# Causal attention on one core: the second transposition of the maxima moved into the next group, the pieces of maxima placed by hand, one step's additions moved from GpSimd to VectorE

## The diff under test

The order within a group is now written out in a table for the first, the steady and the last group of a sequence. T1 of the next group's maxima is no longer the last use of a group: it is made in step 0 of the group that needs it. M (maximum), S (scores) and W (weighted and sums) are placed within each step by the table, and so are T0, the start of the two normalisations on VectorE (N0, N1: one of its four operations behind each following M) and D. D is the addition of step 8's slot, in step 10, which VectorE now does in place of GpSimd, and counts in a semaphore of its own (`a_end`). GpSimd now masks step 8 ahead of step 7's additions, and copies the values for the next group before step 3's mask instead of after it.

```diff
-USES = PIECES[:FIRST + 3] + [("T", 0)] + PIECES[FIRST + 3:] + [("T", 1)]
-NUSE = len(USES)
+NUSE = NPIECE + 2
...
-NADD = 2 * (len(ADDED) - 1)
+NADD = 2 * (len(ADDED) - 2)
...
-def plan(first):
...
+ORDER = {
+    "first": ["S S S T1 S W", "S S S S W", "S S S S W", "M S M S M S M S W", "M S M S M S M S W N0", "M S M S M S M S M W",
+              "T0 M S M S M S M S W", "M S M S M S M S W", "M S M S M S M S M W", "M S M S M S M S W", "M S D M S M S M S W", "M S M S M S M S W"],
+    "mid": ["M M S S S M T1 N1 S W", "M S M S S S M M", "S M S S M S W", "S M S M S S W T0", "S M M N0 S S S W", "S M M S S S M",
+            "M S S S M M S M W", "S M S S M M S W", "M S M S S M S M W M", "M S M S M M S S M W M", "S S M D S M S W", "S M M S S S W"],
+    "last": ["S S S T1 N1 S W", "S S S S W", "S S S S W", "S S S S W", "N0 S S S S W", "S S S S W",
+             "S S S S W", "S S S S W", "S S S S W", "S S S S W", "S D S S S W", "S S S S W"],
+}
+ORDER = {kind: [row.split() for row in rows] for kind, rows in ORDER.items()}
+
+
+def uses(kind):
+
+    pieces, result = list(PIECES), []
+    for token in sum(ORDER[kind], []):
+        if token == "M":
+            result.append(pieces.pop(0))
+        if token in ("T0", "T1"):
+            result.append(("T", int(token[1])))
+    assert kind == "last" or not pieces and sum(u[0] == "P" for u in result[:result.index(("T", 0))]) >= FIRST
     return result
 
 
-IDLE = 600
+USES = {kind: uses(kind) for kind in ORDER}
+USES["start"] = PIECES[:FIRST + 3] + [("T", 0)] + PIECES[FIRST + 3:]
+
+
+def use_bank(k):
+
+    return M_BANKS[LAST_BANK if k == NUSE - 1 else k % 3]
+
+
+def use_free(kind, k):
+
+    return {NUSE - 1: NUSE - 2 + 3, 0: 3 if kind == "start" else 1, 1: 3}.get(k, k + 1)
+
+
...
 def program(...):
...
                     for n in range(4):
+                        if n == 3 and not first:
+                            gate(o_ps, gi * 2)
+                        if n == 3 and not last:
+                            values(g + 1, 1 - u)
...
-                        gate(o_ps, gi * 2)
-                    if not last:
-                        values(g + 1, 1 - u)
-                    for n in (5, 6, 7):
+                    for n in (5, 6):
                         for x in range(2):
                             added(gi, n, x)
                     masked(gi, 8)
-                    masked(gi, 9)
-                    gate(e_mask, gi * len(DIAG) + DIAG.index(8) + 1)
-                    added(gi, 8, 0)
-                    masked(gi, 10)
-                    added(gi, 8, 1)
-                    masked(gi, 11)
+                    for x in range(2):
+                        added(gi, 7, x)
+                    for n in (9, 10, 11):
+                        masked(gi, n)
                     split_attn(g, 0)
...
-                            if n >= 7 and j % 2 == 0:
+                            if 7 <= n < 11 and j % 2 == 0:
                                 gate(a_set, gi * NADD + 2 * max(n - 8, 0) + j // 2 + 1)
+                            if n == 11 and j % 2 == 0:
+                                gate(a_end, gi * 2 + j // 2 + 1)
                             act.wait_ge(st_ps, i + 1)
...
+                def added(gi):
+
+                    gate(e_mask, gi * len(DIAG) + DIAG.index(8) + 1)
+                    for x in range(2):
+                        heads = slice(2 * x, 2 * x + 2)
+                        gate(a_set, gi * NADD + NADD - 1 + x)
+                        v.tensor_tensor(acc[:, heads, :], acc[:, heads, :], work[:, 8 % 3, heads, :], ALU.add).then_inc(a_end, 1)
...
+                def group(g, u, kind="mid"):
+                    k, norm = 0, []
                     for n in range(NSTEP):
...
+                        for token in ORDER[kind][n]:
+                            if token in ("M", "T0", "T1"):
+                                maximum(kind, g, u, k)
+                                k += 1
+                            if token == "M" and norm:
+                                normalise_attn(*norm.pop(0))
+                            if token in ("N0", "N1"):
+                                norm = [(g - int(token[1]), int(token[1]), step) for step in range(4)]
+                            if token == "D":
+                                added(b * NKV + g)
+                        if n in (1, 5, 11):
+                            while norm:
+                                normalise_attn(*norm.pop(0))
...
+                        x = use[1]
+                        pe.wait_ge(m_neg, (b * NKV + g + 1 - x) * 2 + x + 1)
+                        pe.wait_ge(mx_rd, uses_done + use_free(kind, k))
+                        nc.tensor.transpose(bank[0:MROWS, 0:P], negm[:, u if x else 1 - u, x, :], ident[:]).then_inc(m_ps, 1)
...
-                    pe.wait_ge(a_set, gi * NADD + NADD)
+                    pe.wait_ge(a_end, gi * 2 + 2)
...
+                def group(g, u, own, half, kind="mid"):
+
+                    k = 0
                     for n in range(NSTEP):
...
+                        j = 0
+                        for token in ORDER[kind][n]:
+                            if token in ("M", "T0", "T1"):
+                                maximum(kind, g, u, k, half)
+                                k += 1
+                            if token == "S":
+                                scores(g, u, n, own, j)
+                                j += 1
+                            if token == "W":
+                                gathered(g, u, n, kind == "first")
```

More of the change, by code:

```diff
@@ L54 @@
 NPIECE = len(PIECES)
-USES = PIECES[:FIRST + 3] + [("T", 0)] + PIECES[FIRST + 3:] + [("T", 1)]
-NUSE = len(USES)
+NUSE = NPIECE + 2
 LAST_BANK = 1
[L60 to L67, removed]
 MROWS = 4 * GQ
-def before(k):
-    return sum(u[0] == "P" for u in USES[:k])
 WEIGHTED = [[-2, -1], [], [0], [1], [2, 3], [], [4], [5], [6], [7], [8], [9]]
 ADDED = [4, 5, 6, 7, 8]
-NADD = 2 * (len(ADDED) - 1)
+NADD = 2 * (len(ADDED) - 2)
 SUM_FIRST, SUM_END = 9, NSTEP - 1
@@ L89, in sums_of, with before @@
     return m not in ADDED
-def pe_ns(n):
-    w = step_range(n)[1]
-    return (2 if sums_of(n % NSTEP) else 1) * w * 4 / 2.4
-def plan(first):
[L101 to L119, removed]
-    return result
-IDLE = 600
+ORDER = {
[6 rows of a table added]
+}
[8 more added lines that the diff above has]
+    assert kind == "last" or not pieces and sum(u[0] == "P" for u in result[:result.index(("T", 0))]) >= FIRST
+    return result
+USES = {kind: uses(kind) for kind in ORDER}
[4 more added lines that the diff above has]
+    return {NUSE - 1: NUSE - 2 + 3, 0: 3 if kind == "start" else 1, 1: 3}.get(k, k + 1)
+def before(kind, k):
+    return sum(u[0] == "P" for u in USES[kind][:k])
 LAST = [(2, t) for t in range(3)] + [(x, t + 3 * (3 - x)) for t in range(T - 3) for x in (3, 2)] + [(3, t) for t in range(T - 3, T)]
@@ L139, in step_range @@
     return q0, H * (qh + 1) - q0
-PLAN = {first: plan(first) for first in (False, True)}
-START = [[], []] + [list(range(NUSE * n // 10, NUSE * (n + 1) // 10)) for n in range(10)]
+START = [[], []] + [list(range((NUSE - 1) * n // 10, (NUSE - 1) * (n + 1) // 10)) for n in range(10)]
 def program(nc, ids, mask1, mask0, table_w, table_a1, table_a23, chunks, down, cos, sin, perm_up, perm_down, out):
@@ L285, in program @@
         a_set = sem("a_set")
+        a_end = sem("a_end")
         vg_set = sem("vg_set")
@@ L340, in load_group, with max_rows @@
                                  qk_dram[half, bass.ds(g * HD, HD), cols]).then_inc(qk_in[u][x], 16)
-            def max_rows(gi, u, x):
-                gate(mx_rd, gi * NUSE + USES.index(("T", x)) + 1 + 3)
+            def max_rows(b, g, u, x, kind):
+                gi = b * NKV + g
+                uses_done = b * NKV * NUSE if kind == "start" else (gi - 1 + x) * NUSE + NUSE - 1
+                gate(mx_rd, uses_done + USES[kind].index(("T", x)) + 1 + 3)
                 sp.dma_start(m_dram[0, u, x, :, :], f32(m_hi[:, x, :])).then_inc(m_st, 16)
@@ L381, in _ @@
                         load_chunk(b, m + 10, m % 2)
-                max_rows(b * NKV, 0, 0)
+                max_rows(b, 0, 0, 0, "start")
                 gate(p_ps, (b + 1) * (2 * MT))
@@ L389, in _, with group @@
                     gate(p_out[hf], (b + 1) * (MT * 32) + 32)
-                max_rows(b * NKV, 0, 1)
-                def group(g, u, ahead=True):
+                def group(g, u, kind="mid", ahead=True):
                     gi = b * NKV + g
-                    max_rows(gi + 1, 1 - u, 0)
+                    max_rows(b, g, u, 1, kind)
+                    max_rows(b, g + 1, 1 - u, 0, kind)
                     if ahead:
@@ L401, in group @@
                         load_group(b, g + 2, u, 1)
[L402 to L406, removed]
+                group(0, 0, kind="first")
+                with sp.Fori(0, 2) as gg:
+                    group(gg * 2 + 1, 1)
+                    group(gg * 2 + 2, 0)
+                group(5, 1)
```

(93 more changed lines are left out.)

4 lines of the change are left out of this document (2 added, 2 removed).

## What the kernel has to compute

```python
# 4 sequences of 1024 tokens; NH, NKV, HD = 32, 8, 32; all float32
q = rope((x @ Wq.T)...); k = rope((x @ Wk.T)...); v = (x @ Wv.T)...
logits = jnp.einsum('bhqd,bhkd->bhqk', q, k) * scale
logits = jnp.where(causal, logits, jnp.finfo(logits.dtype).min)
attn = jax.nn.softmax(logits, axis=-1)
out = jnp.einsum('bhqk,bhkd->bhqd', attn, v)
return out.reshape(b, s, NH * HD) @ Wo.T
```

## The kernel as it stood

| | before |
|---|---|
| median of 3 runs | 3182.4 us |
| the profiled execution | 3190.29 us, span 3188.6 us |
| busy: TensorE, VectorE, GpSimd, ScalarE | 2829.8, 1603.9, 1422.8, 1094.0 us |
| mean granted TensorE clock | 0.937 |
| one steady group (471.5 to 515.0 us), busy: TensorE, VectorE, GpSimd, ScalarE | 40.5, 28.4, 25.7, 20.9 us of 43.5 |

### One profiled run, no edit

The page is one execution under the profiler, slowest core; times in us unless marked ns, Lnnn a source line. Parts: engine busy times, 40 slices in busy tenths (PEclk is TensorE's granted clock), DMA queues, the critical chain, the costliest instruction groups (busy, mean ns, idle before and its releaser), DMA issues.

```text
span 3188.6 us, 61126 instructions
## 1 busy us (share of the span) xinstructions
PE 2829.8 (89%) x18158; PEld 1988.8 (62%) x18158; DVE 1603.9 (50%) x3002; ACT 1094.0 (34%) x2141; POOL 1422.8 (45%) x1026
## 2 busy tenths in 40 slices
PE   6998999888799999997988999999798899998978
PEld 5875555584777555567577755547658765554865
DVE  4465666151646666614164666651425565664142
ACT  2214445314211444432421244442242124445133
POOL 4324665505232556651523255564142326656424
PEclk9998999998999999998999989999899998999989
DMA  4242221137523212124643412111563432121257
GB/s 140 80 130 66 52 51 26 61 106 234 193 97 119 69 40 51 26 67 140 225 165 118 124 42 49 39 35 59 171 235 124 137 105 53 39 51 27 67 178 254
DMA packets 194111, 322.61 MB, mean 101 GB/s; under 512 B 19089, under 2 KB 103057, under 8 KB 193361
## 3 DMA queue, kind: packets, MB, share of 16 engines
q1 hardware_dynamic: 172560, 245.49, 25.8%
q0 software_dynamic: 21312, 74.20, 6.9%
HBM read 209.51 MB, written 110.10 MB: 100 GB/s over the span
## 4 chain that ended last, share of the span: by engine, by line
PE 68%; issue 10%; DVE 9%; POOL 5%; DMA 4%; ACT 3%; DVEq 1%; SPq 0%; POOLq 0%; ACTq 0%
PE ps L1249 11%; PE ps L1106 10%; PE ps L1124 9%; PE ps L1180 8%; PE ps L1163 8%; PE ps L1189 4%; PE ps L1286 4%; PE ps L1296 4%; POOL trig L539 3%; PE ps L1090 3%; PE ps L1129 2%; DVE mx L914 2%; PE ps L1059 2%; ACT work L703 2%; DVE work L902 1%
## 5 line engine op out<-in xcount | busy, mean ns | idle before, releaser
L914 DVE TENSOR_REDUCE mx<-ps 128x1 f32<-128x512 f32 (+3 forms) x1216 | 757.0, 653 | 455.3 <-PE ps L1129 362.4
L703 ACT ACTIVATE work<-ps 128x512 f32<-128x512 f32 (+3 forms) x1536 | 640.9, 496 | 740.9 <-PE ps L1163 571.3
L1163 PE MATMUL ps<-ring,kst 98*128 98x512 f32 (+3 forms) x1536 | 486.2, 388 | 75.1 <-ACT work L703 64.9
L1124 PE MATMUL ps<-kst,ring 96*128 96x512 f32 (+3 forms) x1536 | 516.7, 391 | 34.0 <-DMA kst<-qk_dram 17.4
L1124 PEld LDWEIGHTS ps<-kst,ring 96*128 96x128 f32 x1536 | 267.9, 195 | 307.2 <-DVE mx L914 184.5
L539 POOL TENSOR_TENSOR trig<-trig,work 128x1024 f32<-128x1024 f32 x192 | 451.5, 2373 | 2.9 <-ACT work L703 2.9
L1106 PE MATMUL ps<-x_hi,ring 128*128 128x512 f32 x1280 | 410.8, 402 | 21.0 <-POOL attn L512 20.6
L1163 PEld LDWEIGHTS ps<-ring,kst 98*128 98x128 f32 x1536 | 271.6, 194 | 220.4 <-ACT work L703 160.2
L471 POOL TENSOR_TENSOR ring<-raw,ring 128x1024 fp32r<-128x1024 f32 x80 | 189.9, 2383 | 437.2 <-ACT ring L631 437.1
L1249 PE MATMUL ps<-ring,x_hi 128*128 128x256 f32 x2048 | 374.3, 284 | 0.0
L1180 PE MATMUL ps<-work,vg 128*32 128x512 f32 (+3 forms) x3072 | 348.8, 544 | 8.2 <-POOL work L529 7.7
(11 more groups left out here) (108 smaller groups left out, 3519.6 us busy)
## 6 DMA issues: line engine op xcount, KB each, us to landing
raw<-chunks_dram SPq DMA_DIRECT2D x118, 512.0 KB, 3.8
ring<-qk_dram SPq DMA_DIRECT2D x192, 256.0 KB, 4.2
qk_dram<-r_hi SPq DMA_DIRECT2D x80, 256.0 KB, 2.1
qk_dram<-attn SPq DMA_DIRECT2D x80, 256.0 KB, 2.5
y_dram<-x_hi SPq DMA_DIRECT2D x32, 512.0 KB, 3.3
y_dram<-x_lo SPq DMA_DIRECT2D x32, 512.0 KB, 4.7
x_hi<-z_dram SPq DMA_DIRECT2D x16, 1024.0 KB, 9.3
out_dram<-h SPq DMA_DIRECT2D x32, 512.0 KB, 6.5
```

Source lines behind the costliest of these rows:

```text
L703: act.activation(work[:, n % 3, j, 0:w], ps[:, S_BANKS[(GQ * n + j) % 3], 0:w], ACT.Exp, scale=SCALE).then_inc(e_set, 1)
L914: v.tensor_reduce(out=mx[:, u, j:j + heads, qt, kh], in_=bank[:, 0:heads * w].rearrange("p (j n) -> p j n", j=heads), axis=AX_X, op=ALU.ma ...
L1124: last = mm_(bank[:, w * j:w * j + w], ring[0:96, 4 * u + j0 + j, P * qt:P * qt + P], kst[0:96, u, H * kh:H * kh + w], start=True, stop=True)
L1163: mm_(ps[:, S_BANKS[(GQ * n + j) % 3], 0:w], kst[0:98, u, P * kt:P * kt + P], ring[0:98, 4 * u + j, q0:q0 + w], start=True, stop=True).the ...
```

## Forecast, written ahead of the run

TensorE was taken to bound the attention stage, with its gaps at each group's end. Gains of 38.0, 37 and 39 us, 114 us at most, less a third, left about 76 us: 3106 us, range 3065 to 3150.

## Timing with the edit

Change in run time: +1.2%.

The changed kernel took 3224.4 us (median, 3218.1 to 3225.8), against 3181.9 us for the kernel before on the same chip: ratio 1.0122, interval 1.0088 to 1.0157. The prediction, 3106 us in a range of 3065 to 3150, was for the other direction.

The account below looks back on a forecast made before the run.

Parts of the forecast that it names:

- three gains, up to 114 us: At each group's end: transposition's wait 38.0 us, ScalarE's wait 37 us, the clock 39 us; 114 us at most.
- a third off for side effects: Taken off the 114 us for VectorE's two additions, GpSimd's later step 7 additions and rows due sooner; about 76 us remain.
- Two additions of 1.2 us on VectorE, near where it paces the maxima: Side effect: VectorE gets two additions, 1.2 us each, 2.4 us per group, near where it also paces the maxima.
- The second transposition's wait goes, 38 us: At the group's end: moved into the next group's first step, its 1.31 us wait goes nearly whole, 38.0 us in 28.
- A loss of some 1 us in each of the four last groups: Groups with no maxima have the first step's rows due sooner, costing some 1 us in each of four.
- Half of GpSimd's last additions gone shortens ScalarE's wait, 37 us: Step 11: ScalarE's wait for GpSimd's additions shrinks, 1.15 us in each of 32 groups, 37 of the 64.9 us.
- GpSimd's later additions of step 7 would hold up ScalarE: Side effect: with step 8's mask first, step 7's additions end about 1.5 us later and may hold up ScalarE in step 10.
- With both gaps gone the clock should not fall, 39 us: Behind the group's end: without both waits the lower clock goes, 28 times 1.4 us, 39 us.
- The strongest way to the other side: Step 10: VectorE frees no bank of maxima, TensorE stands about 3 us in 28 groups, clock falls; about 3200 us; slower 0.05.

## Review

### Why the prediction was wrong

The prediction took three gains, up to 114 us, and a third off for side effects. The main cause of the slower time is the piece that it had counted among the gains: **the addition of step 8 on VectorE, as one block in step 10**. With it given back to GpSimd, in GpSimd's old order, and the rest of the change kept, the kernel takes 3096.3 us, 2.9% below the kernel before (ratio 0.9711, 0.9681 to 0.974); with it the kernel is 1.2% above.

- **Two additions of 1.2 us on VectorE, near where it paces the maxima, cost part of a third of the gain, 38 us for all side effects: this is the step that failed.** They cost 128 us (3224.4 against 3096.3 us). The size of the work was nearly right (2.87 us for the pair, estimated at 2.4) and VectorE is idle for a third of a group, but the work stood where two pieces of maxima were made and not read, and the last piece of a group needs the bank of the piece two before it. TensorE stood 2.1 us in each of 28 groups. Two reductions of 2.33 us in the same place, that depend on nothing, give a gap of 1.56 us and 3168.4 us; the same two additions with one piece read between them give a gap of 0.53 us and 3123.2 us, 2.1% below the kernel before.
- **The second transposition's wait goes, 38 us: right.** The wait fell from 38.0 to 2.5 us. With the transposition moved alone, the kernel took 3116.3 us against 3189.5 us, 73 us less; of the 68.5 us between the profiled spans (3188.6 and 3120.1 us) some 27 us are the clock (402 and 349 us at the lower level), the rest is waits. A loss of some 1 us in each of the four last groups was set against it because the rows come later; all waits for these rows make 2.9 us.
- **Half of GpSimd's last additions gone shortens ScalarE's wait, 37 us: too much, and not what the sum got from it.** The trace of the kernel before has the wait of 1.15 us only 24 times, in the steady groups, and not in each of 32; that is 28 us. Done alone in the kernel before, the move of the additions did take 28.9 us from TensorE's wait for ScalarE, and the time still rose from 3189.5 to 3245.7 us. In the changed kernel that wait is 35 us shorter than before, close to the forecast, but by another way: the hand-made placing takes it away by itself. Without the addition on VectorE TensorE waits 28.3 us for ScalarE, with it 29.8 us. That GpSimd's later additions of step 7 would hold up ScalarE, a side effect of the prediction, comes to no more than this 1.5 us.
- **With both gaps gone the clock should not fall, 39 us: the size came true, but not in the changed kernel.** With the additions given back to GpSimd the time at the lower level fell from 402 to 327 us, which is 37 us of time. In the changed kernel the new gaps lower the clock more than the old ones: the mean granted clock went from 0.937 to 0.925, that is from 402 to 484 us at the lower level, a loss of 41 us. Giving the additions back takes away 58 us of waits and 157 us at the lower level (78 us of time), and these two sum to 136 us, where the spans differ by 134.8 us. More than half of the cost of the additions was the clock.
- **The placing by hand was not priced at all.** Its sign depends on the additions: without them on VectorE it brings 0.5% (ratio 0.9711 with it, 0.9756 without; the two intervals overlap, but every run with it, 3102.5 us at most, is below every run without it, 3106.4 us at least), with them it costs 1.2% (1.0122 and 0.9998). It has waits of its own, 1.3 us in step 6 of 24 groups, where three pieces of step 5 and four of step 6 meet the four operations of a normalisation, and 1.0 us in step 2 of 24 groups.
- **The strongest way to the other side, where slower had 5 chances in 100, is what came.** The prediction named it as VectorE freeing no bank in step 10, 3 us in 28 groups with the clock falling again, 3200 us. Measured are 2.1 us in 28 groups and 3224 us. Only its reason was off in part: the additions start without a wait for GpSimd in the steady groups. That a unit of work was to be put in front of waiting banks could be read from the order alone, and deserved far more than 5 in 100.

What stays open: between before and after, waits (+37 us) and the clock (+41 us) add up to 78 us, and the span grew by 34.8 us. The other 43 us were gained somewhere in time that the profile counts as TensorE busy. The comparison of the transposition moved alone with the kernel that has the hand-made places too, both with GpSimd's additions, points to the placing: TensorE's busy time falls from 2800.7 to 2751.1 us, of which the clock (349 and 327 us at the lower level) explains 11 us. What in the alternation of maxima and scores saves the rest wasn't tried. Nor was the additions' block with the last piece in another bank, by which the gap should be shorter, nor GpSimd's two orders apart from the additions; the kernel with the split additions, which keeps the new order, leaves 0.8% for that order at most.

### What to carry to other kernels

Work for an engine that drains PSUM banks is not priced by the engine's idle share, but by the banks that stay full while it runs and by when the next piece needs one of them: here 2.87 us in one block cost 4.1%, and the same work in two blocks, with one bank drained between them, 0.8% (ratios 1.0122 and 0.9793, against 0.9711 without it). A change made of several parts should be measured part by part: here the transposition's move is a gain by itself, the placing adds to it, and the third part hides both. Where TensorE's clock falls behind gaps, a gap costs more than its length: in these kernels the waits that the work in step 10 brought cost 1.7 to 2.3 times their length in span (33.8 us for 20.4, 91.3 for 42.6 and 134.8 for 58.2 us, with the additions split, with the reductions and with the additions in one block).

### What the runs showed of the hardware

- **The same gap does not cost the same each time.** A gap of 2.1 us was followed by about 10 us at the lower clock once (433.7 us) and by none two groups later (528.2 us). With gaps in the same places, the first five steady groups of each sequence took 42.7 to 50.2 us in the changed kernel, and 44.3 to 44.5 us in the kernel before. Why the clock falls behind one gap and not behind the other stays open.
- **VectorE's addition and GpSimd's work stand in each other's way.** VectorE's addition of 1024 elements took 1.28 us at the shortest and 3.83 us at the longest, in a last group where GpSimd was in an addition of its own; the pair there took 5.39 to 5.40 us in all four. GpSimd's mask took 0.63 us by itself and 1.15 us beside the pair. VectorE's reductions of 1024 elements took 1.21 us in all 64 cases, though GpSimd was in an addition beside them too.

```profile
602.75 4.69 POOL L532 TENSOR_TENSOR trig<-trig,work 128x1024 f32<-128x1024 f32 x2
...
605.27 5.39 DVE L948 TENSOR_TENSOR trig<-trig,work 128x1024 f32<-128x1024 f32 x2 [11.06 <-POOL trig L532]
```

That is the pair in the changed kernel's timeline, with GpSimd's additions ahead of it. The durations of its additions (least, median and most, in ns):

```profile
L948 DVE TENSOR_TENSOR trig<-trig,work x64: 1284/1646/3832, 289.1 to 2997.3; 128x1024 f32<-128x1024 f32 x64
```

And of the reductions, in the kernel that has two of them in the additions' place:

```profile
L964 DVE TENSOR_REDUCE junk<-h x64: 1207/1209/1210, 289.8 to 2937.6; 128x1 f32<-128x1024 f32 x64
```

The Trainium skill, "SBUF — State Buffer", Who interferes with whom, says that an instruction of VectorE with two inputs in SBUF contends with one of GpSimd that reads SBUF, that this contention is over an exclusive lock, and that a reduction never contends. The durations agree: the addition stretches, the reduction doesn't.
